# A perceiver block on one core: moving operand splits between engines and reordering four small pieces of work

### Which function is being tuned?

```python
# x: 2 x 512 x 512, ctx: 2 x 8192 x 512, float32
def xattn(q, kv, mem, w_q, w_kv, w_concat):          # 16 heads of 32
    kvp = mem @ w_kv; k, v = kvp[..., :32], kvp[..., 32:]
    prob = softmax(einsum('bhid,bjd->bhij', heads(q @ w_q), k) / sqrt(32))
    return merge(einsum('bhij,bjd->bhid', prob, v)) @ w_concat
def attn(x, w_qkv, b_qkv, w_proj, b_proj):           # linear attention
    q, k, v = heads3(x @ w_qkv + b_qkv)
    q, k = elu(q) + 1, elu(k) + 1
    kv = einsum('bhnd,bhne->bhde', k, v)
    z = 1 / (einsum('bhnd,bhd->bhn', q, k.sum(2)) + 1e-8)
    return merge(einsum('bhnd,bhde->bhne', q, kv) * z) @ w_proj + b_proj
def ffn(x, gate_w, Wu, Wv, Wo):                      # top 2 of 8 experts
    s = silu(x @ Wu[e]) * (x @ Wv[e]); Y = s @ Wo[e] # for every e
    return sum of the two chosen Y, weighted by their softmax
x = x + xattn(layernorm(x), ctx, ctx, ...)
x = x + attn(layernorm(x), ...)
x = x + ffn(layernorm(x), ...)
```

### What was edited?

Five edits. `wqkv_lo` is made by VectorE in twelve chunks of 128 x 512 instead of by GpSimd in three pieces of 128 x 2048: four chunks within the concat loop, eight within the loop over query tiles. The first low part of the linear attention's output is made before the last tile of that output. The high part of the second batch's queries, one VectorE instruction of 128 x 2048, becomes four ScalarE instructions of 128 x 512 among the copies of the values; two VectorE subtractions of a value tile become one. The first product with unsplit probabilities is issued after the fourth score step of the lead instead of after the seventh. TensorE's row of dummy transposes ahead of the second batch's bounds has 36 instead of 18.

```diff
--- before.py
+++ after.py
@@ -334,6 +334,7 @@
         BOUND_BANK = (7, 3)
         COUNT_BANK = 2
         WARM = 18
+        TAIL_WARM = 36
 
 
 
@@ -527,13 +528,6 @@
             for c in range(DC):
                 pool.wait_ge(s["prob_slot_free"], NP * (WC_FROM + WC_EVERY * c))
                 nc.gpsimd.tensor_copy(wc_early[:, c], wc_sb[:, c]).then_inc(s["wc_high"], 1)
-
-
-            pool.wait_ge(s["heads_ready"], TT)
-            for part in range(3):
-                pool.wait_ge(s["wqkv_high"], part + 1)
-                nc.gpsimd.tensor_tensor(wqkv_lo[part], wqkv_sb[part], wqkv_hi[part].bitcast(F32), ALU.subtract)\
-                    .then_inc(s["wqkv_split"], 1)
 
 
         @block.scalar
@@ -688,6 +682,9 @@
             bound_high(1)
             for i in range(PB):
                 values_high(1, i)
+                if i % 2:
+                    nc.scalar.activation(qhi[1][:, i // 2], queries[1][:, i // 2], ACT.Copy, scale=qpow[:, 1:2])\
+                        .then_inc(s["late_q_hi"], 1)
 
             def exponentials(g):
 
@@ -1050,9 +1047,7 @@
                 from_bank = psum[:, bank, :].rearrange("p (t k two d) -> p k t two d", t=4, k=2, two=2)[:, :, :, 1]
                 if b:
                     nc.vector.tensor_copy(kept(b, 1, i)[:, :, 0:DH], from_bank[:, 1])
-                for blk in range(2):
-                    last = nc.vector.tensor_tensor(v_of[:, blk, :, LOW:OC], from_bank[:, blk], v_of[:, blk, :, 0:DH], ALU.subtract)
-                last.then_inc(s["v_copied"], 1)
+                nc.vector.tensor_tensor(v_of[:, :, :, LOW:OC], from_bank, v_of[:, :, :, 0:DH], ALU.subtract).then_inc(s["v_copied"], 1)
 
             def bound_gap(b):
 
@@ -1138,8 +1133,7 @@
                 values_low(1, i)
             powers_of_values(1)
             high, low, q = (part.rearrange("p c n -> p (c n)") for part in (qhi[1], qlo[1], queries[1]))
-            nc.vector.tensor_scalar(high, q, qpow[:, 1:2], None, ALU.mult).then_inc(s["late_q_hi"], 1)
-            dve.wait_ge(s["late_q_hi"], 1)
+            dve.wait_ge(s["late_q_hi"], DC)
             nc.vector.scalar_tensor_tensor(low, q, qpow[:, 1:2], high, ALU.mult, ALU.subtract).then_inc(s["late_q_ready"], 1)
             dve.wait_ge(s["flag_ready"], 1)
             with dve.If(dve.value_load(go_general[0:1, 0:1], min_val=0, max_val=1) > 0):
@@ -1239,6 +1233,11 @@
                 nc.vector.tensor_tensor(resid[:, t], psum[:, 2 + t % 2, :], resid[:, t], ALU.add)\
                     .then_inc(s["concat_added"], 1)
                 dve.wait_ge(s["concat_added"], t + 1)
+
+            def split_wqkv(part, c):
+
+                dve.wait_ge(s["wqkv_high"], part + 1)
+                low_part(wqkv_lo[part][:, c], wqkv_sb[part][:, c], wqkv_hi[part][:, c]).then_inc(s["wqkv_split"], 1)
 
             split_heads(0)
             split_heads(1)
@@ -1260,6 +1259,9 @@
                 if t < LT - 2:
                     add_sums(LT + 2 + t)
                     finish_heads(LT + 2 + t)
+                if t in (2, 3, 5, 6):
+
+                    split_wqkv(0, (0, 0, 0, 1, 1, 2, 3)[t])
                 if t == TT - 2:
                     tokens_below(1, 0)
             batch_middle(1, 1)
@@ -1285,6 +1287,9 @@
                 dve.wait_ge(s["qkv_qdone"], i + 1)
                 if i == 1:
                     tokens_below(1, 1)
+                if 2 <= i < 6:
+                    for c in range(2 * (i % 2), 2 * (i % 2) + 2):
+                        split_wqkv(i // 2, c)
             link(nc.vector.memset(vf[:, :, :, P:P + 1], 1.0))
             for t in range(TT):
                 dve.wait_ge(s["qkv_k"], t + 1)
@@ -1304,7 +1309,16 @@
                 nc.vector.tensor_tensor(state[:, i, 0:P], ps[:, 0:P], blockmask[:, 0:P], ALU.mult)
                 nc.vector.tensor_scalar(state[:, i, P:P + 4], blockmask[:, P:P + 4], ps[:, P:P + 1], None, ALU.mult)\
                     .then_inc(s["state_done"], 1)
+            def split_linear(t):
+
+                cols = slice(t * P, (t + 1) * P)
+                dve.wait_ge(s["la_copied"], t + 1)
+                low_part(feat_lo[:, :, cols], psum[:, 4 + t % 2, :].rearrange("p (c q) -> p c q", c=DC), feat_hi[:, :, cols])\
+                    .then_inc(s["la_split"], 1)
+
             for t in range(TT):
+                if t == TT - 1:
+                    split_linear(0)
                 dve.wait_ge(s["la_mm"], t + 1)
                 sl = 2 * (t % 2)
                 o = psum[:, sl:sl + 2, 0:2 * (P + 4)].rearrange("p a (c n) -> p a c n", c=2)
@@ -1332,11 +1346,8 @@
 
 
             for t in range(TT):
-                cols = slice(t * P, (t + 1) * P)
-                dve.wait_ge(s["la_copied"], t + 1)
-                low_part(feat_lo[:, :, cols], psum[:, 4 + t % 2, :].rearrange("p (c q) -> p c q", c=DC), feat_hi[:, :, cols])\
-                    .then_inc(s["la_split"], 1)
                 if t:
+                    split_linear(t)
                     add_projection(t - 1)
                     dve.wait_ge(s["proj_added"], t)
                     if t == LT:
@@ -1583,7 +1594,7 @@
 
             pe.wait_ge(s["turned_act"], 2 * PAIRS)
             pe.wait_ge(s["turned_dve"], 2 * PAIRS)
-            for n in range(WARM):
+            for n in range(TAIL_WARM):
                 nc.tensor.transpose(psum[:, COUNT_BANK, 0:P], ident[:], ident[:])
 
             bounds(1)
@@ -1717,11 +1728,16 @@
                 last.then_inc(s["concat_tp"], 1)
 
             pe.wait_ge(consts_ready, CONSTS)
+
             for g in range(LEAD):
                 scores(g)
+                if g == 3:
+                    values_whole(0)
             for g in range(ALL_STEPS):
                 if g + LEAD < ALL_STEPS:
                     scores(g + LEAD)
+                if g == 0:
+                    continue
                 if step_at(g)[1] == 0:
                     values_whole(g)
                 else:
@@ -1765,7 +1781,7 @@
                     transpose_tokens(1, 0)
             concat(TT - 1)
 
-            pe.wait_ge(s["wqkv_split"], 1)
+            pe.wait_ge(s["wqkv_split"], DC)
             tokens_split(1, 0)
             for i in range(DC - 1):
                 multiply_queries(i)
@@ -1774,7 +1790,7 @@
             tokens_split(1, 1)
             for i in range(DC, 2 * DC):
                 multiply_queries(i)
-            pe.wait_ge(s["wqkv_split"], 3)
+            pe.wait_ge(s["wqkv_split"], 3 * DC)
             for t in range(TT):
                 rows = slice(t * P, (t + 1) * P)
                 if t >= 2:
```

### Where does the old version spend its time?

The page is one execution under the profiler, slowest core; times in us unless marked ns, Lnnn a source line. Parts: engine busy times, 40 slices in busy tenths (PEclk is TensorE's granted clock), DMA queues, the critical chain, the costliest instruction groups (busy, mean ns, idle before and its releaser), DMA issues.

```text
span 1504.8 us, 43018 instructions
## 1 busy us (share of the span) xinstructions
PE 1474.4 (98%) x19458; PEld 997.1 (66%) x19458; DVE 1337.0 (89%) x1073; ACT 1141.4 (76%) x1356; POOL 51.4 (3%) x52
## 2 busy tenths in 40 slices
PE   8999899999999999999999999999999989989998
PEld 6676466666666666666666666666666678877787
DVE  3857999999999999999999999999999985576666
ACT  3455699999999999999999999999999943134211
POOL 1010400000000000000000000000000030000000
PEclk9999899999999999999999999999999999999999
DMA  9848230000000000003000000000000020130001
GB/s 356 291 138 240 46 94 2 3 2 2 2 2 2 2 3 2 2 2 106 2 2 2 2 2 2 2 2 2 2 3 2 3 105 1 55 114 0 0 1 56
DMA packets 39052, 62.53 MB, mean 42 GB/s; under 512 B 3346, under 2 KB 14674, under 8 KB 38482
## 3 DMA queue, kind: packets, MB, share of 16 engines
q1 hardware_dynamic: 38868, 59.76, 12.3%
HBM read 51.27 MB, written 2.10 MB: 35 GB/s over the span
## 4 chain that ended last, share of the span: by engine, by line
PE 88%; DVE 9%; ACT 2%; issue 1%; DMA 1%; DVEq 0%; SPq 0%; ACTq 0%
PE psum L1656 29%; PE psum L1705 28%; PE psum L1451 12%; PE psum L1674 7%; PE psum L1479 3%; PE psum L1492 3%; DVE arena L1177 3%; DVE late_parts L927 1%; PE psum L1866 1%; PE psum L1868 1%; PE psum L1867 1%; ACT arena L697 1%; DMA arena<-in_ctx_dram 1%; DVE bn L893 0%; DVE arena L1314 0%
## 5 line engine op out<-in xcount | busy, mean ns | idle before, releaser
L1177 DVE TENSOR_TENSOR arena<-arena 128x2048 bf16<-128x2048 f32 (+1 forms) x456 | 1010.2, 2288 | 9.2 <-ACT arena L697 9.0
L697 ACT ACTIVATE arena<-psum 128x1024 f32<-128x1024 f32 x1024 | 961.0, 1033 | 60.2 <-PE psum L1656 60.0
L1705 PEld LDWEIGHTS psum<-arena 128*128 128x128 bf16 x14560 | 566.3, 98 | 218.0 <-DVE arena L1177 4.2
L1656 PE MATMUL psum<-arena 98*128 98x512 f16 x2048 | 614.0, 381 | 4.8 <-ACT arena L697 3.1
L1705 PE MATMUL psum<-arena 128*128 128x65 f16 x14560 | 593.9, 194 | 0.6 <-DVE arena L1177 0.6
L1451 PE MATMUL psum<-late_parts 128*128 128x512 f32 x864 | 205.7, 394 | 7.1 <-DVE resid L1239 3.7
L1656 PEld LDWEIGHTS psum<-arena 98*128 98x128 f16 x2048 | 130.7, 98 | 108.2 <-ACT arena L697 102.1
L1451 PEld LDWEIGHTS psum<-late_parts 128*128 128x128 f32 x864 | 161.8, 189 | 42.2 <-DVE late_parts L1227 3.9
L1674 PE MATMUL psum<-arena,resid 128*33 128x512 f32 x448 | 118.8, 609 | 0.0
L943 DVE COPY arena<-psum 128x1024 f32<-128x1024 f32 x32 | 39.1, 1223 | 54.6 <-PE psum L1479 54.4
L863 ACT ACTIVATE arena<-psum 128x512 f32<-128x512 f32 x16 | 9.6, 598 | 89.2 <-PE psum L1451 89.2
(11 more groups left out here) (190 smaller groups left out, 694.1 us busy)
## 6 DMA issues: line engine op xcount, KB each, us to landing
arena<-in_ctx_dram SPq DMA_DIRECT2D x32, 1024.0 KB, 7.5
arena<-in_L_attn_w_qkv_dram SPq DMA_DIRECT2D x3, 1024.0 KB, 9.5
resid<-in_x_dram SPq DMA_DIRECT2D x4, 512.0 KB, 9.4
arena<-arena SPq DMA_DIRECT2D x8, 256.0 KB, 4.5
arena<-in_L_ffn_Wu_dram SPq DMA_DIRECT2D x8, 256.0 KB, 4.3
arena<-in_L_ffn_Wv_dram SPq DMA_DIRECT2D x8, 256.0 KB, 4.8
arena<-in_L_ffn_Wo_dram SPq DMA_DIRECT2D x2, 1024.0 KB, 9.1
out_dram<-resid SPq DMA_DIRECT2D x8, 256.0 KB, 2.2
```

The lines of the kernel that those rows point to most:

```text
L697: nc.scalar.activation(place_of(g), psum[:, sl:sl + 2, :].rearrange("p a n -> p (a n)"), ACT.Exp, scale=SCALE).then_inc(s["exp_done"], 1)
L1177: nc.vector.tensor_tensor(prob_lo[:, first - 1:first - 1 + size].rearrange("p a n -> p (a n)"), both, hi, ALU.subtract).then_inc(s["lo_rea ...
L1656: last = nc.tensor.matmul(psum[:, 2 * (g % 2) + a, :], kparts[0:3 * DH + 2, first:first + P], qparts[0:3 * DH + 2, b * H + h, :], start=Tr ...
L1705: mm = nc.tensor.matmul(psum[:, 4 + n % 2, t * OC:(t + 1) * OC], lhs, v, start=first and a == 0 and t == 0 and part == 0, stop=False, skip ...
```

### How long did it take before?

| | before |
|---|---|
| median of 3 runs | 1508.13 us (1507.75 to 1508.27) |
| the profiled execution's own time | 1507.43 us |
| its span in the profile | 1504.8 us |
| TensorE busy | 1474.4 us (98%) |
| VectorE busy | 1337.0 us (89%) |
| ScalarE busy | 1141.4 us (76%) |
| GpSimd busy | 51.4 us (3%) |
| chain that ended last | TensorE 88%, VectorE 9%, ScalarE 2% |

### What was expected?

TensorE, busy for 98% of the span, was taken to bound the kernel, so only its idle or slow moments could be won. 1508.1 - 4.5 - 1.2 - 1.1 gave about 1501.3 us, range 1498.8 to 1504.4 us.

### Did it help?

The kernel now needs 0.61% less time.

The changed kernel takes 1499.53 us (median of 6 runs, 1499.25 to 1499.92) against 1508.09 us (1507.56 to 1508.34, 6 runs) for the one before: a ratio of 0.9939 with a 95% interval of 0.9928 to 0.995, or 8.56 us less. (The ratios are given as recorded, and differ a little from the quotient of the medians, which is 0.9943 here.) The profiled execution took 1499.46 us with a span of 1497.4 us, 7.4 us less than the span of before.

The account below looks back on a forecast made before the run.

Parts of the forecast that it names:

- three terms: Gains forecast at three places: concat loop 4.5 us, linear attention 1.2 us, start of the long loop 1.1 us.
- What the chunks would give back: Concat stretch: 0.8 us of the 5.3 us saved is lost again, leaving a term of 4.5 us.
- the removable part: Concat loop: without GpSimd's weight subtraction, TensorE's 3.71 us idle and its slow twelve matmuls (4.56 against 3.00 us) go, 5.3 us.
- the next tight link: Concat stretch: the first batch's normalisation becomes the next limit, one reason for taking 0.8 us back.
- the eight chunks between the query tiles: Query tiles: VectorE's eight chunks end about when the key product wants them, another reason for the 0.8 us.
- The linear attention: TensorE's 1.80 us wait for the first low part: made one tile earlier, it comes 1.3 us sooner; 1.2 us taken.
- The loop's start: Long loop's start: VectorE and GpSimd take turns, so of a removed 2.27 us piece only VectorE's own 1.1 us is won.
- The early unsplit product: Long loop's start: issuing the unsplit product earlier only keeps TensorE out of the way; no gain of its own counted.
- fits into idle time: Long loop's start: the longer warm-up takes only time in which TensorE idles; no gain of its own counted.
- The feared way to a slower kernel: Twelve chunks (7.7 us) on TensorE's path, early product delaying first exponentials 2.5 us: about 1513 us; chance of slower 0.02.

### Why was the prediction right?

The forecast was 1501.3 us, by 6.8 us in three terms, and 1499.53 us were measured. All three mechanisms held. The terms add up to 0.6 us less than the 7.4 us by which the span shrank, and 1.2 us more were gained than the two profiled spans show.

**The main cause is GpSimd's long subtraction of the projection weights, which held up VectorE, and through it TensorE.** Before, an instruction of four elements a partition on VectorE took 4.18 us, ending with GpSimd's piece; ScalarE's square root waited for it, and behind that the high part of the heads for the next concat product. TensorE idled 3.71 us, and its next twelve matmuls took 4.56 us instead of 3.00 at a granted clock of 0.63. With the subtraction moved to VectorE, and nothing else changed, the kernel took 1502.87 us against 1507.81, 4.9 of the 8.6 us, and the stretch from the last values of the long loop to the first query product of the second batch shrank from 47.44 to 42.65 us, as in the full change. With much the same load put back on GpSimd beside the full change (11.2 us of subtractions for the 13.75 of before), its result used by nobody, the kernel took 1505.74 us. So it is not that the low parts came late or that VectorE is the better engine for them: what costs is that the two engines cannot do such instructions at once. With GpSimd still making all low parts, but in twelve instructions instead of three, the kernel took 1503.66 us, so most of the gain (4.2 us; 3.64 of the 4.79 us of the stretch) needs only shorter GpSimd instructions.

The Trainium skill, "SBUF — State Buffer", section "Who interferes with whom", says that a VectorE instruction that uses both of its ports, or has two inputs in SBUF while GpSimd reads SBUF, contends with GpSimd for a shared pair of ports, and that whoever comes first keeps it for the whole instruction. These traces agree, though they don't show which ports an instruction uses: a four-element scalar operation waits to the end of a GpSimd piece (4.18 us, or 1.30 with smaller pieces), a subtraction of two SBUF operands takes up to 3.57 us instead of 0.69, while batch statistics (0.69 us) and operations fed from PSUM (0.75 us) keep their time beside GpSimd.

**What the chunks would give back was the mis-sized step.** The prediction took 5.3 us as the removable part (3.71 of idle time and 1.6 of slow matmuls) and gave 0.8 us back, for the first batch's normalisation as the next tight link and for the eight chunks between the query tiles. The stretch gained 4.79 us, so about 0.5 was given back: one wait of 0.97 us came, and another shrank by 0.52 us, which no step of the prediction named (5.3 - 0.97 + 0.52 is 4.85). Neither of the two reasons given held. The normalisation did not hold TensorE up: the transposes that wait for it follow the concat product at 1228.76 without a gap. The eight later chunks cost nothing, since from 1247.51 on TensorE runs through query and key products without a wait, and the next stage is as long as before (54.54 against 54.56 us). What cost was two of the first four chunks. They stand ahead of the low parts of the first batch's tokens, in a stretch (1227.30 to 1234.87) in which VectorE has nothing to spare, and TensorE waits 0.97 us for these low parts. Where GpSimd made the weights' low parts in small pieces and VectorE none, this wait was 0.17 us. That 0.8 came near 0.5 is in part luck.

**The linear attention: 1.2 us forecast, 1.34 us in the traces.** With the first low part back in its old place alone, the kernel took 1500.85 us, the wait was 1.80 us again and the stage 21.70 us long, as before. The projection's later rounds did not absorb it (175.05 us to the end, against 174.99).

**The loop's start: 1.1 us forecast, 1.36 us in the traces.** The step was that VectorE and GpSimd take turns there, so that only VectorE's own time for the removed instruction is won (1.1 us, not the 2.27 us it spanned). The rows that the prediction points at don't show the 1.1 us; it is what is left of the instruction behind GpSimd's piece, which ended at 175.84 (174.66 + 2.27 - 175.84). The step held: the first values came 2.85 us sooner, 2.05 us of which stood in the next wait for VectorE. The stretch from VectorE's scaling of the keys to the last values can be compared in other runs. With the old start of the loop (the kernel before, and two runs that changed only who makes the weights' low parts) it took 1041.48, 1041.28 and 1041.24 us, and with the new one (the changed kernel, and two runs that changed only things behind the loop) 1040.12, 1040.13 and 1040.09. So it repeats to 0.1 or 0.2 us, and the gain is 1.1 to 1.4 us; the kernel before was the slowest of the first three, its granted clock being 0.52 between 180.4 and 187.2 us. With the queries' high parts back on VectorE alone it took 1041.98 us, 1.86 more than with the full change. Of these, 0.97 is the instruction's own cost in the chain, and 0.89 a stretch in which TensorE ran at a granted clock of 0.51. The early unsplit product was forecast to matter little, and with it undone the loop took 1040.20 us.

The longer warm-up did what it is for: TensorE idled 0.32 instead of 2.35 us ahead of the bounds, and their matmuls took 2.01 us instead of 3.56. The value transposes behind them still wait for VectorE's scaling of the keys, which the warm-up doesn't touch (164.74 against 164.53 us), and so begin only 0.4 us sooner, and VectorE then waits for GpSimd's piece as before. This is what "fits into idle time" says, but the warm-up's effect on the time was not measured by itself. Nor was that of the merged subtraction of the value tiles.

**What stays open.** The spans differ by 7.4 us, the medians by 8.56. The profiled execution of before (1507.43 us) was 0.66 us faster than its median, and 2.63 us of it lay outside its span, against 2.06 us of the changed one's. The 0.57 us repeat: in the executions of before that were timed beside the other runs, 2.57 to 2.69 us lay outside the span, and in those of the changed kernel 1.80 to 2.15. With only the weights' low parts moved to VectorE it was 1.93 to 2.15 us, so they come with that edit; what makes them is not shown.

The feared way to a slower kernel, with all twelve chunks (7.7 us) on TensorE's path, did not come about. Two chunks stood on it, for at most the 0.97 us of that wait, and for the other ten VectorE had time to spare. Nor did the early unsplit product hold up the exponentials by 2.5 us: the loop took 0.08 us less with it than without.

### What carries over to other kernels?

When a tiny VectorE instruction takes microseconds, look at what GpSimd is doing at its end: if both end together, the length of GpSimd's instruction is the likely cost, and cutting it in pieces, or moving it to an engine that has gaps of a chunk's length, can give the time back, as both did here (4.15 and 4.94 us). Where the wait stands in front of TensorE, its price is the idle time plus the slower clock behind it, here 3.7 + 1.6 us. When an instruction is taken out of a chain in which two engines alternate, count only its own work, not the waiting that its duration contains.

### What did the runs show of the hardware?

- A VectorE instruction's size says nothing of its wait: an instruction of four elements a partition took 4.18 us beside a GpSimd piece of 128 x 2048, 1.30 us beside one of 128 x 512 and 0.17 us without.
- The waiting goes both ways: GpSimd's cast of 128 x 1024 took 1.04 us alone and 2.98 us behind a VectorE instruction, its subtraction 2.13 and 4.07 us.
- Smaller GpSimd pieces were about a tenth dearer: twelve of 128 x 512 took 10.01 + 5.05 = 15.1 us, with some waiting for VectorE in it, against 13.75 us for three of 128 x 2048.
- With 36 dummy transposes in a gap instead of 18, the bounds' eight matmuls of 512 columns took 2.01 us at a granted clock of 1.00 instead of 3.56 us at 0.53, and the transposes behind them began only 0.4 us sooner, since they waited for VectorE.
